# The experts' gathered rows turned by DMA transposes issued from ScalarE, with two turned buffers and two sets of accumulators

## The edit

TensorE's transposes and ScalarE's copy of the turned rows go, and with them their PSUM buffer. ScalarE issues one DMA transpose per slot instead, from `xg` to `xg_t`, both in SBUF, at the start of the slot before the one that uses it. `xg_t` has two buffers, and so have the accumulators of the first product; the first product of slot s waits for the activation of slot s - 2 instead of s - 1. GpSimd's next gather into a buffer waits for the transfer out of it.

```diff
--- before.py
+++ after.py
@@ -1197,14 +1197,13 @@
     at_slot = [flat(e_parts[q][:])[:, 0:MARKS * SLOTS].rearrange("p (r m s) -> p r m s", r=2, s=SLOTS)
                for q in range(2)]
 
-    p_xt = ps("p_x_turned", [P, 1024], F16)
-    p_egu = ps("p_expert_gate_up", [P, 512], F32)
+    p_egu = [ps(f"p_expert_gate_up{q}", [P, 512], F32) for q in range(2)]
     p_y = ps("p_expert_down", [P, 512], F32)
     p_gu = [ps(f"p_gate_up{q}", [P, 512], F32) for q in range(2)]
     p_dn = [ps(f"p_down{m}", [P, 512], F32) for m in range(TB)]
 
-    rank = p_egu[:, 0:T * E].rearrange("p (t e) -> p t e", t=T)
-    total = p_egu[:, T * E:T * E + E]
+    rank = p_egu[0][:, 0:T * E].rearrange("p (t e) -> p t e", t=T)
+    total = p_egu[0][:, T * E:T * E + E]
     token_table = p_y[:, 0:SLOTS]
 
     consts_ready = sem("consts_ready")
@@ -1224,7 +1223,7 @@
     dn_in = [sem(f"dn_in{q}") for q in range(2)]
     gu_high, gu_low, dn_high, dn_low = sem("gu_high"), sem("gu_low"), sem("dn_high"), sem("dn_low")
     pick_set, gathered = sem("pick_set"), [sem(f"gathered{q}") for q in range(2)]
-    e_turned, xg_t_ready = sem("e_turned"), sem("xg_t_ready")
+    turned = [sem(f"e_turned{q}") for q in range(2)]
     e_gated, e_silu_ready, e_act_ready = sem("e_gated"), sem("e_silu_ready"), sem("e_act_ready")
     e_high_ready, e_low_ready = sem("e_high_ready"), sem("e_low_ready")
     e_downed, y_ready, y_saved = sem("e_downed"), sem("y_ready"), [sem(f"y_saved{q}") for q in range(2)]
@@ -1363,7 +1362,7 @@
                 s = i * 2 + q
                 if not first:
 
-                    pool.wait_ge(e_turned, s - 1)
+                    pool.wait_ge(turned[q], i * 16)
                 pool.tensor_copy(pick_now[q][:], tokens[:, bass.ds(s, 1)]).then_inc(pick_set, 1)
                 pool.wait_ge(pick_set, s + 1)
                 pool.sem_inc(pool_paced, 1)
@@ -1380,6 +1379,7 @@
                 pool.wait_ge(unused_saved, 16)
 
                 pool.wait_ge(gu_low, 2 * (FEW + 1))
+                pool.wait_ge(turned[0], 16 * (FEW // 2 + 1))
                 for q in range(2):
                     pool.wait_ge(gu_in[q], 16 * ((FEW + 3 + 1 - q) // 2))
                     pool.wait_ge(dn_in[q], 16 * (FEW // 2 + 1))
@@ -1434,23 +1434,13 @@
                     if m == TB - 1 or u == BLOCKS * FC - 1:
                         mm.then_inc(downed, 1)
 
-        def turn(s, pair, q):
-            pe.wait_ge(gathered[q], pair * 16 + 16)
-
-            wait_from(pe, xg_t_ready, s)
-            for r in range(2):
-                for c in range(KC):
-                    tr = pe.transpose(p_xt[:, (r * KC + c) * P:(r * KC + c + 1) * P],
-                                      xg[q][:, r, c * P:(c + 1) * P], ident16[:])
-            tr.then_inc(e_turned, 1)
-
-        def gate_up(s):
-            pe.wait_ge(xg_t_ready, s + 1)
+        def gate_up(s, pair, q):
+            pe.wait_ge(turned[q], pair * 16 + 16)
             pe.wait_ge(gu_low, s * 2 + 2)
-            wait_from(pe, e_act_ready, s)
+            wait_from(pe, e_act_ready, s - 1)
             for n in range(2 * FE // P):
                 cols = slice(n * P, (n + 1) * P)
-                mm = three(p_egu[:, cols], KC, lambda a, c: gu16[:, a, c, cols], lambda b, c: xg_t[:, b, c, :])
+                mm = three(p_egu[q][:, cols], KC, lambda a, c: gu16[:, a, c, cols], lambda b, c: xg_t[q][:, b, c, :])
             mm.then_inc(e_gated, 1)
 
         def expert_down(s, q):
@@ -1487,9 +1477,7 @@
             for k, r, now in places(i):
                 s, pair = slot(i, k)
                 if r == 0 and real(s, used):
-                    gate_up(s)
-                if r == 1 and real(s, used) and real(s + 1, used):
-                    turn(s + 1, slot(i, k + 1)[1], (k + 1) % 2)
+                    gate_up(s, pair, k % 2)
                 if r == 2 and real(s - 1, used):
                     expert_down(s - 1, (k + 1) % 2)
                 if now:
@@ -1502,8 +1490,6 @@
                     ranks()
                 if now and now[0] == "D" and MARK_FROM <= now[1] < MARK_TO:
                     use_marks(now[1])
-                if now == ("D", FIRST_TURN - 1):
-                    turn(0, 0, 0)
         all_blocks(pe, body)
 
     def scalar(act):
@@ -1518,22 +1504,24 @@
             cs = slice(h * 2, h * 2 + 2)
             act.activation(gu16[:, 0, cs, :], gu_raw[q][:, cs, :], ACT.Copy, scale=WS).then_inc(gu_high, 1)
 
-        def copy_rows(s):
-            act.wait_ge(e_turned, s + 1)
-            wait_from(act, e_gated, s)
-            act.activation(xg_t[:].rearrange("p r c m -> p (r c m)"), p_xt[:], ACT.Copy).then_inc(xg_t_ready, 1)
+        def turn(s, pair, q):
+            act.wait_ge(gathered[q], pair * 16 + 16)
+
+            wait_from(act, e_gated, s - 1)
+            act.dma_start_transpose(out=xg_t[q][:].rearrange("p r c m -> p (r c) m"), in_=flat(xg[q][:]))\
+               .then_inc(turned[q], 16)
 
         def body(i, used=SLOTS):
             for k, r, now in places(i):
                 s, pair = slot(i, k)
+                if r == 0 and real(s, used) and real(s + 1, used):
+                    turn(s + 1, slot(i, k + 1)[1], (k + 1) % 2)
                 if r == 0 and real(s, used):
                     act.wait_ge(e_gated, s + 1)
                     wait_from(act, e_act_ready, s)
-                    act.activation(e_silu[:], p_egu[:, 0:FE], ACT.Silu, scale=1.0 / WS).then_inc(e_silu_ready, 1)
+                    act.activation(e_silu[:], p_egu[k % 2][:, 0:FE], ACT.Silu, scale=1.0 / WS).then_inc(e_silu_ready, 1)
                 if r < 2 and real(s, used) and real(s + 1, used):
                     split_gu(s + 1, slot(i, k + 1)[1], (k + 1) % 2, r)
-                if r == 1 and real(s, used) and real(s + 1, used):
-                    copy_rows(s + 1)
                 if r == 2 and real(s - 1, used):
                     act.wait_ge(e_downed, s)
 
@@ -1558,9 +1546,9 @@
                         act.wait_ge(logits_ready, 1)
                         act.activation(sgate[:], logits[:, :, E], ACT.Exp, scale=-1.0).then_inc(exps_out, 1)
                 if now == ("G", FIRST_TURN):
+                    turn(0, 0, 0)
                     for h in range(2):
                         split_gu(0, 0, 0, h)
-                    copy_rows(0)
         all_blocks(act, body)
 
     def vector(dve):
@@ -1708,7 +1696,7 @@
                .then_inc(a_low_ready, 1)
 
         def expert_hidden(s, q):
-            up = p_egu[:, FE:2 * FE]
+            up = p_egu[q][:, FE:2 * FE]
             dve.wait_ge(e_silu_ready, s + 1)
             wait_from(dve, e_low_ready, s)
             wait_from(dve, e_downed, s - 1)
@@ -1853,7 +1841,7 @@
             keep["gu16"] = lsb("gu16", [P, 2, KC, 2 * FE], F16)
             keep["dn16"] = lsb("dn16", [P, 2, FE // P, D], F16)
             keep["xg"] = [lsb(f"xg{q}", [P, 2, D], F16) for q in range(2)]
-            keep["xg_t"] = lsb("xg_t", [P, 2, KC, P], F16)
+            keep["xg_t"] = [lsb(f"xg_t{q}", [P, 2, KC, P], F16) for q in range(2)]
             keep["e_silu"], keep["e_act"] = lsb("e_silu", [P, FE], F32), lsb("e_act", [P, FE], F32)
             feeding = feed_forward(nc, late, sem, io, dram, keep, out, *projection[4:])
```

## What the kernel has to compute

```python
def ffn(x):                                   # x: 2048 x 512, after a layer norm
    shared = silu(x @ shared_w_gate.T) * (x @ shared_w_up.T) @ shared_w_down.T   # hidden size 1408
    shared = shared * sigmoid(x @ shared_gate_w.T)
    probs = softmax(x @ gate_w.T)             # 16 experts
    rw, sel = top_k(probs, 2);  rw = rw / rw.sum(-1, keepdims=True)
    g, h = split(einsum('nd,edf->nef', x, w_gate_up), 2)   # 2 x 256 columns per expert
    expert_out = einsum('nef,efd,ne->nd', silu(g) * h, w_down, combine)
    return expert_out + shared
```

## The kernel as it stood

| | us |
|---|---|
| median of 3 runs | 1064.55 (1063.74 to 1068.66) |
| the profiled execution, its own time | 1063.64 |
| its span | 1061.6 |
| TensorE matmul, busy | 1022.6 (96%) |
| VectorE, busy | 843.9 (79%) |
| ScalarE, busy | 680.6 (64%) |
| share of TensorE in the chain that ended last | 81% |
| granted TensorE clock, experts' stage | full (1.00) |

### One profiled run, no edit

One profiled execution on the slowest core, in us unless ns is written; L12 is line 12 of the kernel. 1 busy time (PEld: TensorE's weight loads), 2 busy tenths in 40 slices (PEclk: granted clock), 3 DMA queues, 4 the chain that ended last, 5 costly groups with the idle time before them and its releaser, 6 DMA issues.

```text
span 1061.6 us, 33871 instructions
## 1 busy us (share of the span) xinstructions
PE 1022.6 (96%) x14604; PEld 860.4 (81%) x14604; DVE 843.9 (79%) x1453; ACT 680.6 (64%) x716; POOL 129.1 (12%) x196
## 2 busy tenths in 40 slices
PE   4998989999999999998899999999999999999998
PEld 4867989999999999973567787787787787786775
DVE  5859899999999999969979766677667677675565
ACT  3739899999999999937632155655555565553100
POOL 4000000000000000011100111121121121110740
PEclk9988999999999999999989999999999999999999
DMA  9971113252141214129761257777777777777851
GB/s 262 108 164 22 53 52 106 78 94 61 53 92 53 89 56 102 43 47 295 191 233 58 83 158 239 237 244 240 245 251 229 242 250 251 239 217 263 245 182 50
DMA packets 100197, 163.97 MB, mean 154 GB/s; under 512 B 38976, under 2 KB 38976, under 8 KB 97984
## 3 DMA queue, kind: packets, MB, share of 16 engines
q1 hardware_dynamic: 89520, 133.88, 40.0%
q0 software_dynamic: 10528, 27.93, 13.0%
HBM read 140.55 MB, written 21.10 MB: 152 GB/s over the span
## 4 chain that ended last, share of the span: by engine, by line
PE 81%; DVE 10%; ACT 4%; issue 2%; DMA 2%; SPq 0%; DVEq 0%; POOL 0%; POOLq 0%
PE p_gate_up L1408 20%; PE acc_later L883 12%; PE p_expert_gate_up L1408 10%; PE p_down L1432 10%; PE acc_first L883 7%; PE acc_later L886 7%; PE p_expert_down L1408 5%; PE acc_first L886 4%; PE p_b L265 2%; PE p_x_turned L1443 2%; ACT over L675 2%; PE p_a L265 1%; DVE mask L533 1%; DMA g<-g 1%; DMA x<-in_x 1%
## 5 line engine op out<-in xcount | busy, mean ns | idle before, releaser
L675 ACT ACTIVATE over<-a_row,neg_b 128x2048 int8<-128x2048 f32 x176 | 338.2, 1993 | 0.0
L1408 PE MATMUL p_gate_up<-x_parts,w_shared_parts 128*128 128x256 f16 x2112 | 246.4, 274 | 1.2 <-issue 1.1
L1408 PEld LDWEIGHTS p_gate_up<-x_parts,w_shared_parts 128*128 128x128 f16 x2112 | 205.5, 98 | 37.1 <-issue 2.1
L883 PE MATMUL acc_later<-g,pick 128*128 128x132 f16 x2560 | 230.9, 222 | 0.9 <-DVE pick L810 0.7
L886 PE MATMUL acc_later<-g,mask 128*128 128x66 f16 x2560 | 230.3, 193 | 0.0
L883 PEld LDWEIGHTS acc_later<-g,pick 128*128 128x128 fp8e4 x2560 | 228.4, 96 | 1.4 <-DVE pick L810 0.8
L886 PEld LDWEIGHTS acc_later<-g,mask 128*128 128x128 fp8e4 x2560 | 228.4, 98 | 0.0
L1551 ACT ACTIVATE silu<-p_gate_up 128x256 f32<-128x256 f32 x88 | 33.6, 383 | 183.5 <-PE p_gate_up L1408 183.5
L883 PE MATMUL acc_first<-g,pick 128*128 128x132 f16 x1536 | 142.9, 224 | 6.1 <-DVE pick L805 4.9
L883 PEld LDWEIGHTS acc_first<-g,pick 128*128 128x128 fp8e4 x1536 | 139.1, 97 | 7.6 <-DVE pick L805 5.3
L886 PE MATMUL acc_first<-g,mask 128*128 128x66 f16 x1536 | 142.2, 195 | 0.0
(11 more groups left out here) (201 smaller groups left out, 1265.3 us busy)
## 6 DMA issues: line engine op xcount, KB each, us to landing
w_raw<-in_w_gate_up SPq DMA_DIRECT2D x43, 1024.0 KB, 5.9
w_raw<-in_w_down SPq DMA_DIRECT2D x42, 512.0 KB, 5.8
a_row<-a_rows SPq DMA_DIRECT2D x16, 1024.0 KB, 4.8
y_rows<-y_out SPq DMA_DIRECT2D x40, 256.0 KB, 5.9
w_raw<-in_w_shared SPq DMA_DIRECT2D x11, 768.0 KB, 6.7
x<-in_x SPq DMA_DIRECT2D x8, 1024.0 KB, 8.4
g<-g POOLq DMA_DIRECT2D x16, 264.0 KB, 3.8
mask<-in_adj_t POOLq DMA_DIRECT2D x16, 256.0 KB, 20.1
```

Of the source, the lines that this page charges most:

```text
L675: act.activation(over[o % OVER][:], a_row[h % 2][:], ACT.Sign, scale=-1.0, bias=keep["neg_b"][:, h * T + j:h * T + j + 1]).then_inc(over_r ...
L883: of_pick = pe.matmul(out, pick[j % RING][:, t * P:(t + 1) * P].bitcast(F8), operands[:, 0:2, j], start=(j == 0 and r == 0), stop=False, s ...
L1408: mm = pe.matmul(out_ap, lhs(a, c), rhs(b, c), start=(n == 0), stop=(n == 3 * count - 1))
```

## On the chip

Change in run time: +5.8%.

| | before | after |
|---|---|---|
| median | 1065.04 us | 1129.28 us (1118.11 to 1134.3) |
| ratio of the times | 1 | 1.0578, 95% interval 1.0548 to 1.0609 |
| the profiled execution: its time; its span | 1063.64; 1061.6 us | 1133.5; 1131.5 us |
| TensorE matmul busy | 96% | 91% |
| granted TensorE clock, mean | 0.99 | 0.965 |

The change costs some 64 us. Ratios leave disturbed executions out, so they can differ slightly from the quotient of two medians.

What follows compares the result with a forecast made beforehand. The prediction took TensorE's own work to bound the experts' slots: 24.4 us saved, less 4.9 us in slots held by the weights and 3 us for late arrivals, gives 16.5 us, so 1048 us, range 1040 to 1108 us.

Steps and rivals of the forecast that it cites:

- the bound of each slot: Experts' stage, 620 to about 985 us: TensorE is busy nearly throughout, so its own work sets each of 40 slots.
- 2 slots of 10 gain nothing: Slots with a shared gate-up step directly behind the expert's first product: the weights set the start; 8 of 40 lose 4.9 us.
- The 0.40 us that the prediction called TensorE's idling: Before TensorE resumes at 816.67, after VectorE's second split of the weights ends at 816.60: 0.40 us of idling despite the transposes.
- 0.61 us a slot: TensorE's eight transposes in each expert slot: taking them away saves 0.61 us a slot, 24.4 us over 40 slots.
- Some 3 us more I expect to go to late arrivals now and then.: Experts' slots: occasional late arrivals take some 3 us off the saving.
- At that rate the share would be near 87%, and 93% in slots shorter by 0.6 us: just enough.: DMA engines in mid-stage: queues' 76% plus 256 KB more a slot at the gathers' 11.1% still fits.
- the rows have some 7.5 us to land: Turned rows, from ScalarE's issue to their use: some 7.5 us available; a store of their size landed after 5.8 us.
- The prediction's rival: Transposing transfer lands late or fills the DMA engines: at 9.0 us, slots of 9.45 us, 1105 us; chance of slower 0.38.
- the issue on ScalarE: One added issue a slot in front of the expert's SiLU, where ScalarE idled 2.43 us: free up to that length.

## Review

### Why the prediction was wrong

The prediction was 1048 us with a range up to 1108 us; measured were 1129.28 us.

**The main cause.** The DMA transpose of 256 KB a slot takes over twice the DMA time of a plain transfer of that size, in a stage where weights, gathers and stores had the DMA engines busy 77% of the time already. In the slots that share rises to 93%, each transfer takes longer, and the turned rows come late: TensorE waits 55.5 us for them and then, at a lower granted clock, takes 17.2 us longer for the first product. With a plain copy in the same place, same buffers and waits, the kernel took 1063.35 us; with the transposes kept and half of the experts' weights loaded, 1059.53 us. Either change alone removes the loss, so both the kind of transfer and the load beside it are needed for it.

**Right for the kernel before: TensorE is the bound, and not all slots can use the time.** The prediction took TensorE as the bound of each slot, and said that 2 slots of 10 gain nothing, since VectorE's split of the weights sets their start. With no turning at all TensorE stands idle for 0.4 us in front of eight of the 40 first products, and such a slot lasts 8.43 us (727.45 to 735.88 us) as it did before the change, 8.44 us (808.26 to 816.70 us). The 0.40 us that the prediction called TensorE's idling was that of its weight load; its matmuls had no gap there, as the transposes filled it. In the changed kernel TensorE was no longer the bound: it stood idle for 58.5 of the slots' 404.3 us.

**Mis-sized: what the transposes cost TensorE.** The prediction took 0.61 us a slot, the busy time of the eight. The next group starts before they have ended; timeline of the kernel before, 873 to 876 us:

```profile
873.40 0.61 PE L1443 MATMUL p_x_turned<-ident,xg 128*128 128x128 f16 x8
873.85 2.78 PE L1408 MATMUL p_gate_up<-x_parts,w_shared_parts 128*128 128x256 f16 x24
```

From start to start it is 0.45 us: 18 us over 40 slots, 14.4 us in the 32 that can use them. Without any turning the stage got 13.4 us shorter and the kernel about 10 us faster, 1056.02 us. That was the most to be had, and 1048 us out of reach even with transfers that cost nothing.

**Mis-sized: "Some 3 us more I expect to go to late arrivals now and then.".** The prediction put this term into its sum without working it out. The waits for the turned rows came to 55.5 us.

**Failed: "At that rate the share would be near 87%, and 93% in slots shorter by 0.6 us: just enough."** This step gave the new transfer the DMA time of a gather of the same size. The 41 transfers of a run took 7.2% of the engines' time over the span in 43296 packets of 248 bytes; the same bytes as plain copies took 2.7% in 5904 packets. In mid-stage the new queue took 18.7%, where the prediction had 11.1%. Worked out from shares and slot lengths, the DMA time of a slot went from 6.5 us (0.76 of 8.54 us) to 9.4 us (0.93 of 10.1 us), more than a slot of 8.5 us has; the prediction's rate gives some 7.4 us. As a rate, an estimate from the same rows, 5.09 MB in 18.7% of 200 us is 136 GB/s of engine time, against 279 GB/s for the weight loads and stores beside them and 370 GB/s for plain copies in the same place. The Trainium skill ("Advanced Engine Details and Errata", section "X-Bar Transpose (TRN2)") says that TRN2's transposing DMAs are as fast as regular ones, with 350 to 400 GB/s expected. By this reckoning these traces disagree: 136 GB/s next to the loads and 147 GB/s with half of the weights, each under half of the plain copies' rate; the measurement decides.

**Failed: "the rows have some 7.5 us to land".** A store of that size had landed after 5.8 us, and this was taken for the transpose. It landed after 9.4 us in the median, 14.7 us at the longest, and 3.1 us at the shortest. The prediction's rival named just this: with rows landing after 9.0 us, slots of 9.45 us and 1105 us. It is what happened, and it was still too cheap: by the same sum 9.4 us gives slots of 9.85 us and some 1122 us, and measured were slots of 10.1 us and 1129.28 us. It left out two things:

- The ring. A gather can't start before the transpose has emptied its buffer, and a transpose can't start before the gather has filled it. Gathers slowed down too, from 3.8 to 7.0 us. The medians of gather and transpose and 1 us between them give 17.4 us for two slots, 8.7 us a slot, where a slot had lasted 8.54 us: no slack, so that every later landing costs time. One such round trip took 21.5 us. Three buffers of each kind and a lead of two slots brought the kernel from 1129.28 to 1082.4 us. What then stays is 1.2% over the kernel before, or some 2.2% over the kernel with no turning at all. That is close to the price of the load alone: a transpose that nobody waits for, added to the kernel before, costs 1.9%.
- The clock. After long waits TensorE ran at a lower granted clock. Stretches of 803 to 815 us after (us, then busy time and count of TensorE, its weight load, VectorE, ScalarE and GpSimd, the granted clock, DMA share, GB/s):

```profile
803.00:807.00 4.00, 0.77 (x4) 0.16 (x2) 2.33 (x4) 1.54 (x2) 0.00 (x0) 0.95 1.08 177
807.00:811.30 4.30, 4.27 (x49) 4.20 (x50) 0.00 (x0) 0.00 (x0) 1.16 (x2) 0.65 1.06 329
811.30:815.00 3.70, 3.70 (x30) 2.81 (x29) 3.15 (x5) 2.27 (x3) 0.00 (x0) 1.00 1.16 240
```

TensorE had idled 3.26 us before 807.03. The first product then took 4.25 us in place of 2.84 us, with a mean granted clock of 0.65, so much of it at the lower level (1.2 GHz); from 811.3 us on the upper one (2.4 GHz) was back. The next wait, 0.94 us before 818.73 us, had no such effect: that first product took 2.85 us. Over the kernel this product's busy time rose from 113.7 to 130.9 us.

**Not the issue on ScalarE.** The prediction allowed it 2.43 us. It took 1.25 us mostly, and ScalarE was less busy than before, 645.9 us in place of 680.6 us. With half of the weights loaded the issues stayed as long, and the loss was gone.

What stays open: why the packets of a transpose take so much engine time. Only their size and the sum of their time were measured. The two sets of accumulators weren't tried alone; with no turning, they and the missing transposes together gave 0.9%. Why the start and the tail of the changed kernel are 7 us longer together wasn't tried either.

### What to carry to other kernels

Work that moves from a full engine to the DMA engines has to be priced by the engine time of that kind of transfer, not by its bytes, and added to the share of the very stage it lands in. Here the 512 KB loads landed after 5.8 us where the queues' shares added up to 77%, 6.2 us at 84% (with a spare plain copy a slot), 8.6 us at 91% (the changed kernel) and 9.6 us at 107% (with a spare transpose a slot). A hop put into a ring of buffers has to be counted with the other hops of the ring: sum their times from issue to landing, and divide by the number of slots that the buffers cover. With two buffers that gave 8.7 us a slot for the changed kernel, 7.4 us with a plain copy and 6.2 us with half of the weights; of slots of some 8.5 us only the first is over, and only that kernel lost time. And what a short group of matmuls costs is read from start to start, not from its busy time.

### What the runs showed of the hardware

- A DMA transpose of 256 KB in SBUF (f16, 128 x 1024) moves in packets of about 248 bytes. It landed after 3.1 us at best, 5.7 us (median) beside 0.75 MB of loads a slot and 9.4 us beside 1.5 MB. With three buffers and two slots of lead it was 16.4 us. A plain copy in the same place landed after 6.6 us beside 1.5 MB.
- Issuing it held ScalarE's queue for 1.25 us, against 0.47 us for the plain copy.
- With transposes spare and unneeded, the plain loads and stores beside them took 72.0% in place of 64.8% of the engines' time for nearly the same bytes, and with spare plain copies 63.9%: the transposes slow down their neighbours.
